# First weight fold fed piece by piece through eight PSUM banks, VectorE's pieces interleaved with ScalarE's casts, inverse tables moved in the order

## The edit

Four things move. The first fold takes all eight banks at once and goes piece by piece: for each of pieces 0 to 2 it runs the high x table-high, high x table-low and low x table-high products into all eight banks, and with piece 3 it finishes the banks one by one. VectorE computes the sum (or difference) of piece c+1 ahead of the low part of piece c, in all six parts, and the first table's low part stands behind the first sum. The inverse tables' high and low parts are made ahead of the draining of the sixth fold. TensorE waits for these tables ahead of the first inverse instead of ahead of the first projection.

```diff
--- before.py
+++ after.py
@@ -1100,19 +1100,33 @@
 
             def even_part(w):
 
-                for c in range(4):
+                def even_sum(c):
                     vector.wait_ge(d_raw[c], 16 * (w + 1))
                     if 4 * w + c >= 2:
                         m = 4 * w + c - 2
                         vector.wait_ge(v_wp, 8 * (m // 4) + m % 4 + 1)
                         vector.wait_ge(a_wp, 8 * (m // 4) + m % 4 + 1)
                     vector.tensor_tensor(SM[c % 2][:], RAW[c][:, 0], RAW[c][:, 1], ALU.add).then_inc(v_sd, 1)
+
+                even_sum(0)
+                if w == 0:
+                    t_low(0)
+                for c in range(4):
+                    if c < 3:
+                        even_sum(c + 1)
                     vector.wait_ge(a_wp, 8 * w + c + 1)
+                    vector.wait_ge(v_sd, 8 * w + c + 1)
                     vector.tensor_tensor(WPL[w][0][:, c], SM[c % 2][:], WPH[w][0][:, c], ALU.subtract).then_inc(v_wp, 1)
 
             def odd_part(w):
+
+                def difference(c):
+                    vector.tensor_tensor(RAW[c][:, 0], RAW[c][:, 0], RAW[c][:, 1], ALU.subtract).then_inc(v_sd, 1)
+
+                difference(0)
                 for c in range(4):
-                    vector.tensor_tensor(RAW[c][:, 0], RAW[c][:, 0], RAW[c][:, 1], ALU.subtract).then_inc(v_sd, 1)
+                    if c < 3:
+                        difference(c + 1)
                     vector.wait_ge(a_wp, 8 * w + 4 + c + 1)
                     vector.wait_ge(v_sd, 8 * w + 4 + c + 1)
                     vector.tensor_tensor(WPL[w][1][:, c], RAW[c][:, 0], WPH[w][1][:, c], ALU.subtract).then_inc(v_wp, 1)
@@ -1257,7 +1271,6 @@
             def pv(i):
                 return pspair[i][:].rearrange("p (o t) -> p o t", o=4)
 
-            t_low(0)
             even_part(0)
             odd_part(0)
             t_low(1)
@@ -1272,10 +1285,10 @@
             fold_low(2, 0)
             ln_scale(0)
             ln_low(0)
-            fold_low(2, 1)
             for i in range(2):
                 vector.wait_ge(a_ih, i + 1)
                 vector.tensor_tensor(IL[:, i], IST[i][:], IH[:, i], ALU.subtract).then_inc(v_il, 1)
+            fold_low(2, 1)
             vector.wait_ge(v_il, 2)
             for t in range(NT_A):
                 spectrum_kv(t, 0)
@@ -1677,10 +1690,11 @@
             fold_high(2, 0)
             ln_rstd(0)
             ln_high(0)
-            fold_high(2, 1)
+            scalar.wait_ge(p_fold, 2 * NF + KC)
             for i in range(2):
                 scalar.wait_ge(d_ist[i], 16)
                 scalar.copy(IH[:, i], IST[i][:]).then_inc(a_ih, 1)
+            fold_high(2, 1)
             for t in range(NT_A):
                 take_v(t, 0)
                 take_q(t, 0)
@@ -1889,6 +1903,9 @@
                 mm.then_inc(signal, 1)
 
             def inverse(t):
+                if t == 0:
+                    tensor.wait_ge(a_ih, 2)
+                    tensor.wait_ge(v_il, 2)
                 tensor.wait_ge(a_lh, NP * (t + 1))
                 tensor.wait_ge(v_ll, NP * (t + 1))
                 for i in range(NINV):
@@ -1902,15 +1919,39 @@
                                     start=(k == 0 and j == 0), stop=(k == 2 and j == 3))
                     mm.then_inc(p_inv, 1)
 
-            fold(0, 0)
+            def first_fold():
+                banks = [take_bank("fold", dc) for dc in range(KC)]
+
+                def part(dc, c, k):
+                    wt, trans = ((WPH, TH), (WPL, TH), (WPH, TL))[k]
+                    return tensor.matmul(
+                        banks[dc][:], wt[0][0][:, c, dc * 128:(dc + 1) * 128], trans[:, 0, c],
+                        start=(c == 0 and k == 0), stop=(c == 3 and k == 1))
+
+                tensor.wait_ge(a_th, 1)
+                for c in range(3):
+                    tensor.wait_ge(a_wp, c + 1)
+                    for k in (0, 2, 1):
+                        if k == 2:
+                            tensor.wait_ge(v_tl, 1)
+                        if k == 1:
+                            tensor.wait_ge(v_wp, c + 1)
+                        for dc in range(KC):
+                            part(dc, c, k)
+                tensor.wait_ge(a_wp, 4)
+                tensor.wait_ge(v_wp, 4)
+                for dc in range(KC):
+                    for k in (0, 2, 1):
+                        mm = part(dc, 3, k)
+                    mm.then_inc(p_fold, 1)
+
+            first_fold()
             fold(0, 1)
             fold(1, 0)
             fold(1, 1)
             fold(2, 0)
             ln_stats(0)
             fold(2, 1)
-            tensor.wait_ge(a_ih, 2)
-            tensor.wait_ge(v_il, 2)
             for t in range(NT_A):
                 tensor.wait_ge(a_xnh, t + 1)
                 tensor.wait_ge(v_xnl, t + 1)
```

## The computation

```python
xn = layernorm(x)                                   # x: (8, 2048, 1024), one batch element per core
q, k, v = xn @ Wq.T, xn @ Wk.T, xn @ Wv.T           # 1024 x 1024 weights
mem = cumsum(fft(k) * fft(v), axis=sequence)
attn = ifft(mem * conj(fft(q))).real
h = silu(tlin(xn, w1, s1)) * tlin(xn, w2, s2)       # ternary weights, hidden size 4096
h = gelu(tlin(h, h1, sh1)); h = gelu(tlin(h, h2, sh2))
out = x + attn + tlin(h, w3, s3)
```

## Baseline

| | before |
|---|---|
| runs, us | 5154.34, 5180.78, 5731.57 |
| profiled execution, time / span of its slowest core (core 2) | 5154.24 us / 5152.7 us |
| spans of the eight cores | 5148.8 to 5152.7 us |
| busy: PE / VectorE / ScalarE / GpSimd | 97% / 56% / 23% / 28% of the span |
| chain that ended last | PE 94%; DVE 2%; issue 1%; DMA 1%; ACT 1% |
| PE busy in the first 40 us, of 40 | 10.98 us |
| six folds and first projections | up to about 200 us of the span |

### Profiler output for the unedited kernel

How to read it: one execution, slowest core, us unless ns; L and a number is a source line. 1 busy time by engine, 2 the same in 40 slices (tenths; PEclk the granted TensorE clock), 3 DMA queues, 4 the chain that set the end, 5 groups by cost and what they waited for, 6 DMA issues and landing times.

```text
span 5152.7 us, 97878 instructions; the slowest of 8 cores (5148.8 to 5152.7 us)
## 1 busy us (share of the span) xinstructions
PE 4993.1 (97%) x40312; PEld 3966.9 (77%) x40416; DVE 2899.3 (56%) x3231; ACT 1193.3 (23%) x1443; POOL 1431.1 (28%) x518
## 2 busy tenths in 40 slices
PE   7999997899999999999999999999999999999997
PEld 3788886744444448678888888888888888888886
DVE  6455455655445443248767645665565456755655
ACT  3222212233333321101221132112211321122113
POOL 0111101111111110116435403364263033643633
PEclk9999998999999999999999999999999999999998
DMA  3343138999989972143232322322222222222222
GB/s 123 74 83 61 56 81 175 186 233 206 221 216 205 221 178 79 54 110 86 78 104 83 109 95 91 95 75 78 75 77 97 83 95 91 79 75 78 76 75 74
DMA packets 317879, 570.53 MB, mean 111 GB/s; under 512 B 16896, under 2 KB 212480, under 8 KB 298752
## 3 DMA queue, kind: packets, MB, share of 16 engines
q1 hardware_dynamic: 188736, 474.08, 29.1%
q0 software_dynamic: 128704, 90.19, 12.9%
HBM read 477.17 MB, written 120.59 MB: 116 GB/s over the span
## 4 chain that ended last, share of the span: by engine, by line
PE 94%; DVE 2%; issue 1%; DMA 1%; ACT 1%; POOL 0%; DVEq 0%; SPq 0%; ACTq 0%; POOLq 0%
PE ps L2058 41%; PE ps L2007 17%; PE ps L1941 14%; PE ps L1886 10%; PE ps L2072 6%; PE ps L2028 2%; PE ps L1867 2%; PE ps L1900 1%; DMA TB<-xnl_scr 1%; DVE REG L1491 0%; DMA xc_scr<-TO 0%; ACT REG L1839 0%; DVE W3O L1425 0%; DVE WS L1255 0%; DVE ACTL L1325 0%
## 5 line engine op out<-in xcount | busy, mean ns | idle before, releaser
L2058 PE MATMUL ps<-HL,SLAB 128*128 128x256 bf16 x19968 | 2186.2, 273 | 11.2 <-DVE REG L1491 11.2
L2058 PEld LDWEIGHTS ps<-HL,SLAB 128*128 128x128 fp8e4 x19968 | 1956.0, 98 | 241.2 <-issue 12.2
L1084 POOL TENSOR_TENSOR TMP<-REG 128x2048 f32<-128x2048 f32 x156 | 734.8, 4714 | 1999.9 <-DVE HL L1411 1445.6
L1491 DVE TENSOR_TENSOR REG<-REG,ps 128x1024 f32<-128x1024 f32 x684 | 794.9, 1214 | 457.6 <-PE ps L2058 456.9
L1793 ACT CAST HL<-TMP 128x2048 bf16<-128x2048 f32 x156 | 295.7, 1897 | 1515.3 <-PE ps L2058 1071.7
L1411 DVE TENSOR_TENSOR HL<-TMP,HL 128x2048 bf16<-128x2048 f32 x156 | 464.6, 2983 | 261.0 <-ACT HL L1793 260.5
L2007 PE MATMUL ps<-ACTH,CHUNK 128*128 128x512 bf16 x2006 | 521.5, 380 | 7.8 <-ACT CHUNK L1723 5.7
L2007 PE MATMUL ps<-ACTL,CHUNK 128*128 128x512 bf16 x2008 | 521.1, 380 | 2.1
L1941 PE MATMUL ps<-HTB,SLABG 128*128 128x256 bf16 x4608 | 507.0, 273 | 0.0
L1941 PEld LDWEIGHTS ps<-HTB,SLABG 128*128 128x128 fp8e4 x4608 | 450.9, 98 | 52.2
L1084 POOL TENSOR_TENSOR TMP<-TMP,REG 128x2048 f32<-128x2048 f32 x90 | 451.3, 5015 | 12.9
(11 more groups left out here) (166 smaller groups left out, 4028.7 us busy)
## 6 DMA issues: line engine op xcount, KB each, us to landing
SLAB<-hmix SPq DMA_DIRECT2D x312, 512.0 KB, 3.8
HRAW<-h1c SPq DMA_DIRECT2D x64, 1024.0 KB, 8.5
HRAW<-h2c SPq DMA_DIRECT2D x64, 1024.0 KB, 8.9
SLABG<-gmix SPq DMA_DIRECT2D x84, 512.0 KB, 3.5
hmix<-MADE POOLq DMA_DIRECT2D x64, 640.0 KB, 12.3
SLAB<-w3m SPq DMA_DIRECT2D x42, 512.0 KB, 3.3
hmix<-CHUNK POOLq DMA_DIRECT2D x96, 128.0 KB, 14.2
XT<-x_ds SPq DMA_DIRECT2D x8, 1024.0 KB, 16.0
```

Source lines behind the costliest of these rows:

```text
L1084: gpsimd.tensor_tensor(TMP[m % 2][:], a, REG[src][:, b], ALU.add if sg > 0 else ALU.subtract,).then_inc(g_sum, 1)
L1491: vector.tensor_tensor(blk, blk, pr, ALU.add if sg > 0 else ALU.subtract).then_inc(v_out, 1)
L2058: mm = tensor.matmul(dst[:, TH_F * o:TH_F * (o + 1)], SLAB[k % 4][:, o, kc, :], HL[u.use % 3][:, hl, kc], start=(hl == 0 and kc == 0), sto ...
```

## On the chip

Change in run time: -0.58%.

The kernel after the change took 5139.34 us, the median of 9 runs, against 5180.78 us before. The ratio is 0.9942 with a 95% interval of 0.9918 to 0.9966: faster, clearly beyond the noise, and by far less than 2%. The best runs are 5132.85 and 5153.41 us, 20.6 us apart; the profiled executions have spans of 5131.3 and 5152.7 us, 21.4 us apart.

What follows compares the result with a forecast made beforehand. The prediction took the kernel, where the change acts, as bound first by preparing the first weight, then by TensorE. Gains of 13.5 and 14.5 us, 28 us in all, off the profiled 5154 us gave about 5127 us, range 5112 to 5155.

Steps and rivals of the forecast that it cites:

- the second term: Layernorm sums and inverse tables, ahead of the sixth fold and at the first projections: waits and lowered clock go, 14.5 us.
- The first fold starts at about 14 us and ends near 37: Kernel start: with the sum first, the first fold starts at about 14 us instead of 29, ends near 37 instead of 51.6.
- The second weight part and the table are ready near 38 us, a gain of 13.5 us: Ahead of the second fold: interleaved pieces cost VectorE about 2.4 us instead of 3.6, all ready near 38 us; gain 13.5 us.
- The wait at the layernorm sums goes: Before the sixth fold: the third weight's odd part ends some 4 us earlier, so TensorE's 2.2 us wait goes.
- The clock loss of 2 us: Behind the layernorm sums wait: 2 us of lowered clock, 0.96 in 120 to 160 us, counted as gain.
- The table wait of 7.7 us goes, with its clock loss: At the first projections: the 7.7 us wait for inverse tables goes, and about 2 us of the clock of 0.87.
- What is gained early stays: After the early kernel: all 28 us lie on the chain and what follows is bound by TensorE, so the gain should stay.

## Looking back

### Why the prediction was right in the total and wrong in one term

The forecast was 5127 us, a gain of 28 us made of 13.5 us at the first fold and 14.5 us at the layernorm sums and the inverse tables. The kernel took 5139.34 us in the median, 5132.85 at best, and the gain between the profiled executions is 21.4 us, three quarters of what was forecast: the second term came out, and of the first less than half. The positions below are those of the slowest core of each kernel, unless a mean is named. The main cause of the measured gain is that TensorE, which is the chain for 95% of the span, lost three waits early in the kernel: 14.7 us at the first weight, 2.2 at the layernorm sums and 7.7 at the inverse tables, and got one new wait of 6.0 us; nothing behind them took the lead back.

- **The first fold starts at about 14 us and ends near 37**: it started at 14.33 and ended at 36.99 us. Right.
- **The second weight part and the table are ready near 38 us, a gain of 13.5 us**: this step failed. They were ready at 42.2 us, the second fold started at 42.93, and the gain left at the end of the fifth fold was 5.8 us. I had priced an interleaved piece at two VectorE passes of 1.22 us, as if nothing ran beside them. But GpSimd makes the layernorm additions of the first tile from 28.7 us on, and three passes beside them took 3.37, 2.29 and 1.74 us, 3.7 us too many. With these additions held back until the second table was split, each pass took 1.22 us, the table was ready at 38.8 us and the second fold started at 39.53. The price stood in the trace of the kernel before, where two passes beside the same additions took 1.98 and 2.28 us. The Trainium skill, "SBUF — State Buffer", section "SBUF: two separate sides", states that a VectorE operation with two SBUF inputs and a GpSimd operation that reads SBUF cannot use their shared pair of ports together: the one that starts first holds it for its whole instruction and the other is blocked. The trace agrees: the pass that starts 0.9 us behind GpSimd's first addition takes 3.37 us, while eight drains, which read one input from PSUM, take 4.87 us with the additions beside them and without.
- **No clock loss was priced behind a wait in the second fold**: the new wait of 6.0 us was followed by matmuls at half the clock for 5 to 6 us (four in 1.86 us instead of 1.03), and the second to fifth folds lasted 85.7 us instead of 82.9, so 2.8 us more were given back (1.3 to 2.8 us on cores 0 to 3). With the additions held back the wait was 1.2 us, the second to fifth folds lasted 82.9 us, and the first projection came 5.5 us earlier as a mean of cores 0 to 3.
- **The wait at the layernorm sums goes**: it went, because the third weight's odd pieces took 9.8 us (from 109.45 us to the start of the layernorm squares behind them, 119.22) instead of 15.2 (115.29 to 130.48), so that the squares begin 9.4 us before the fifth fold ends instead of 4.0. The clock loss of 2 us that I had added for this wait is on three of the eight cores of the kernel before (0.96 over 120 to 160 us), among them the slowest, from which I had read it; on the other five the same wait left the clock at 1.00. **The table wait of 7.7 us goes, with its clock loss**: it went. Both together were put at 14.5 us; the lead grew from 5.8 to 20.2 us across them, 14.4 us, and 13.1 us as a mean of cores 0 to 3. Right. Moving the tables alone gave 9.4 us; the whole change without them left the wait at 7.7 us.
- **What is gained early stays**: it stayed, 20.2 us at the second tile's sums and 21.4 us at the end.

Started bank by bank, with everything else changed, the first fold begins 11.6 us later and the projections only 4.2 us later. So most of the gain is not in the piecewise start: at the second tile's sums 15.3 of 19.5 us are there without it, 9.4 of them with the tables alone, which leaves some 6 us for VectorE's order by subtraction; no run had that order alone. What stays open is the part of the medians' difference of 41 us that neither the 20.6 us between the best runs nor the 21.4 us of the traces account for: several runs of before lie near 5180 us, and none of these was profiled.

### What to carry to other kernels

Starting an engine earlier is worth only what the next stage can follow: find the stage's slowest feeder (here VectorE's passes for the second fold) and price it with everything that will run beside it at its new place, also work of an engine that is nowhere near the chain. A wait that depends on tables not needed until much later is best taken away by its order: here it stayed at 7.7 us when the fold ahead of it started 8 us earlier. And price a wait on TensorE with the clock behind it, read on more than one core: a second fold that started 3.4 us earlier brought 5.5 us by the end of the fifth, as a mean of four cores.

### What the runs showed of the hardware

Two-input VectorE passes of 128x1024 f32 took 1.22 us alone and up to 3.37 us beside GpSimd's additions, and the additions were stretched too: the first took 3.18 us instead of 2.35, the next two 3.74 instead of 2.13. Beside passes that read PSUM neither was: 4.87 us for the eight, 2.35 and 2.13 us. TensorE's granted clock stood at 0.91 to 0.96 over 40 to 80 us behind a wait of 4.4 to 6.0 us on all eight cores, and at 1.00 behind one of 0.6 to 1.9 us on all eight with the additions held back. Behind one of 2.2 us before the change it stood at 0.96 on three cores and at 1.00 on five, and with the tables alone moved on four and four; at the lower of its two levels (1.2 instead of 2.4 GHz) four matmuls take 1.86 us.
